# Attention and routed experts on one core: PSUM banks in rotation with a release semaphore each, another order of the engines' pieces, and softmax reciprocals spread by TensorE

**Profiler page.** How to read it: one execution, slowest core, us unless ns; L and a number is a source line. 1 busy time by engine, 2 the same in 40 slices (tenths; PEclk the granted TensorE clock), 3 DMA queues, 4 the chain that set the end, 5 groups by cost and what they waited for, 6 DMA issues and landing times.

```text
span 848.9 us, 13242 instructions
## 1 busy us (share of the span) xinstructions
PE 659.7 (78%) x4306; PEld 440.6 (52%) x4306; DVE 570.5 (67%) x1274; ACT 459.7 (54%) x1400; POOL 246.8 (29%) x214
## 2 busy tenths in 40 slices
PE   7476767886768788976687886777778798999993
PEld 3243334553444356534443564444345548999993
DVE  2749989989588697886886888669963341443432
ACT  2477778889437468874465678647763011111110
POOL 0053431024262310322633000101100124666653
PEclk9777798997776999967679998678889889999998
DMA  3695039200003933000049072001000037877630
GB/s 129 154 327 151 26 70 217 39 1 0 1 26 77 184 56 64 1 0 1 26 100 179 14 194 67 1 1 39 19 1 1 25 104 240 269 256 259 250 122 1
DMA packets 54500, 78.33 MB, mean 92 GB/s; under 512 B 10231, under 2 KB 41725, under 8 KB 52608
## 3 DMA queue, kind: packets, MB, share of 16 engines
q1 hardware_dynamic: 45728, 64.50, 28.5%
q10 hardware_dynamic: 4880, 6.16, 2.6%
q0 software_dynamic: 3824, 6.83, 2.5%
HBM read 58.06 MB, written 22.15 MB: 94 GB/s over the span
## 4 chain that ended last, share of the span: by engine, by line
PE 44%; DVE 28%; ACT 15%; issue 6%; POOL 3%; DMA 2%; ACTq 1%; SPq 0%; POOLq 0%; DVEq 0%
ACT w_exp L1142 10%; PE wide_ps L1030 10%; DVE mneg L1364 9%; DVE w_exp L1387 6%; PE pv_ps L845 4%; PE wide_ps L807 3%; PE wide_ps L878 3%; PE wide_ps L780 3%; PE misc L925 2%; DVE diff L1387 2%; PE misc L1041 2%; PE pv_ps L1041 2%; PE misc L789 2%; PE s_ps L829 2%; PE misc L953 2%
## 5 line engine op out<-in xcount | busy, mean ns | idle before, releaser
L1142 ACT ACTIVATE w_exp<-wide_ps,mneg 128x256 f32<-128x256 f32 (+3 forms) x512 | 266.9, 554 | 164.4 <-DVE mneg L1364 163.4
L1364 DVE TENSOR_REDUCE mneg<-wide_ps 128x1 f32<-128x384 f32 (+3 forms) x352 | 208.8, 633 | 42.7 <-PE wide_ps L809 41.7
L807 PE MATMUL wide_ps<-w_exp 96*128 96x256 bf16 (+3 forms) x512 | 136.8, 343 | 37.1 <-ACT w_exp L1142 28.7
L1387 DVE SCALAR_TENSOR_TENSOR w_exp<-w_exp,ratio 128x128 f32<-128x128 f32 (+3 forms) x172 | 119.3, 719 | 2.1
L1142 ACT ACTIVATION_READ_ACCUMULATOR w_exp<-wide_ps,mneg 128x1 f32 x512 | 117.2, 229 | 0.0
L807 PEld LDWEIGHTS wide_ps<-w_exp 96*128 96x128 bf16 x512 | 50.4, 110 | 103.5 <-ACT w_exp L1142 49.2
L809 PE MATMUL wide_ps<-mask,identb 128*128 128x128 bf16 (+2 forms) x352 | 96.2, 273 | 0.0
L845 PE MATMUL pv_ps<-w_exp,work 128*32 128x128 f32 (+2 forms) x532 | 63.6, 356 | 34.7 <-ACT work L1154 19.7
L1030 PE MATMUL wide_ps<-tables,w_exp 128*128 128x128 f32 x736 | 87.6, 278 | 0.0
L1030 PEld LDWEIGHTS wide_ps<-tables,w_exp 128*128 128x128 f32 x736 | 85.7, 195 | 0.1
L829 PE MATMUL s_ps<-ident,w_exp 128*128 128x128 f32 x429 | 77.5, 306 | 5.7 <-DVE w_exp L1387 3.5
(11 more groups left out here) (166 smaller groups left out, 1155.7 us busy)
## 6 DMA issues: line engine op xcount, KB each, us to landing
w_exp<-w_up_in SPq DMA_DIRECT2D x23, 1024.0 KB, 5.3
w_exp<-q_parts SPq DMA_DIRECT2D x96, 128.0 KB, 5.8
slot_tokens<-x ACTq DMA_DIRECT2D x1, 4864.0 KB, 31.9
work<-x_in SPq DMA_DIRECT2D x8, 512.0 KB, 8.1
w_exp<-w_down_in SPq DMA_DIRECT2D x8, 512.0 KB, 8.7
q_parts<-w_exp SPq DMA_DIRECT2D x6, 512.0 KB, 6.7
w_exp<-k_parts SPq DMA_DIRECT2D x18, 128.0 KB
gated_rows<-work SPq DMA_DIRECT2D x4, 512.0 KB, 6.4
```

The lines of the kernel that those rows point to most:

```text
L807: nc.tensor.matmul(o[:, n], q_stack[0:KROWS, qt, (2 * g + s) * 4 + r + n, :], k_stack[0:KROWS, b % 2, 2 * g + s, 0:qt + 1, :], start=(n == ...
L1142: ins = nc.scalar.activation(probs[:, K % NPROB, s, n * w:(n + 1) * w], ring(v)[:, n * w:(n + 1) * w], ACT.Exp, bias=mneg[:, (2 * K + s) % ...
L1364: nc.vector.tensor_reduce(out=mneg[:, (2 * K + s) % 6, 0:heads], in_=ring(v)[:, 0:heads * w].rearrange("p (r k) -> p r k", r=heads), axis= ...
L1387: ins = nc.vector.scalar_tensor_tensor(diffs[K % NDIFF][:, here], probs[:, K % NPROB, 1, here], ratio[:, pair, K % 2, n:n + 1], probs[:, K ...
```

**Old kernel.**

| | before |
|---|---|
| median of three runs | 848.89 us (846.95 to 850.22) |
| profiled execution | 850.68 us, span 848.9 us |
| TensorE busy | 659.7 us (78%) |
| VectorE busy | 570.5 us (67%) |
| ScalarE busy | 459.7 us (54%) |
| GpSimd busy | 246.8 us (29%) |
| chain that ended last | PE 44%, DVE 28%, ACT 15%, issue 6%, POOL 3% |

**Computes.**

```python
q1, q2, k1, k2 = rope(...)                    # halves of x @ Wq, x @ Wk
a1 = softmax(q1 @ k1.T * scale + causal); a2 = softmax(q2 @ k2.T * scale + causal)
out = (a1 - lam * a2) @ v                     # per head
out = (out - mean(out, (time, channel))) * rsqrt(var(out) + EPS) * gn_w + gn_b
x = layernorm(x + (out * 0.8) @ Wo)
e = argmax(x @ router_w.T); gate = sigmoid(max logit)
routed = expert_e(x * gate)                   # silu(g) * u, then down
shared = silu_mul(x @ shared_gate_up) @ shared_down
return layernorm(x + routed + shared)
```

**Modification.**

- The PSUM tensors `wide_ps`, `s_ps` and `misc` become one tensor of seven banks. Four rotate among the scores and the query and key projections, three among the turned differences and all other tasks. Each bank has its own semaphore; a use waits for the bank's previous use, whatever engine released it.
- ScalarE's step takes the lagging copy of the turned difference first. VectorE's step is split: the reciprocals stand between the two maxima, the ratio behind the second, with a semaphore between ratio and difference.
- GpSimd's broadcast copy of the reciprocals goes. TensorE multiplies an identity with the reciprocals broadcast to 32 columns, four key groups by four, straight into the bank.
- The statistics and the centring are cut into more tasks, and the table of tasks, the steps of the next batch's rotary pieces and casts, and the tail are ordered anew.
- The experts behind the tail use the same banks under other names.

```diff
-put(FIRST, 15, "end", ("denom", 1, 0))
-put(FIRST, 18, "end", ("stat", 0, 0))
+put(FIRST, 16, "mid", ("denom", 1, 0))
+put(FIRST, 19, "end", ("stat", 0, 0))
+put(FIRST, 20, "mid", ("stat", 1, 0))
 put(FIRST, 20, "end", ("bias", 0, 0))
-put(FIRST, 31, "end", ("denom", 2, 0))
-put(FIRST, 35, "end", ("residual", 0, 0))
+put(FIRST, 30, "mid", ("denom", 2, 0))
+put(FIRST, 37, "end", ("residual", 0, 0))
...
-put(MIDDLE, 3, "end", ("denom", 3, 1), ("prep", 3, 0))
-put(MIDDLE, 4, "end", ("prep", 4, 0))
+put(MIDDLE, 3, "end", ("prep", 3, 0))
+put(MIDDLE, 4, "end", ("denom", 3, 1), ("prep", 4, 0))
 put(MIDDLE, 5, "end", ("prep", 5, 0))
 put(MIDDLE, 6, "end", ("prep", 6, 0))
-put(MIDDLE, 7, "end", ("denom", 0, 0), ("stat", 1, 1), ("prep", 7, 0))
-put(MIDDLE, 8, "end", ("mean", 0, 1))
-put(MIDDLE, 10, "end", ("var", 0, 1))
+put(MIDDLE, 7, "end", ("denom", 0, 0), ("stat", 2, 1), ("stat", 3, 1), ("prep", 7, 0))
+put(MIDDLE, 9, "end", ("mean", 0, 1))
+put(MIDDLE, 10, "mid", ("centre", 0, 1), ("centre", 1, 1))
+put(MIDDLE, 11, "mid", ("var", 0, 1))
...
-put(MIDDLE, 18, "end", ("retake", 1, 1), ("project", 3, 1), ("x2", 2, 1), ("stat", 0, 0))
+put(MIDDLE, 18, "end", ("stat", 0, 0), ("retake", 1, 1), ("x2", 2, 1))
+put(MIDDLE, 19, "mid", ("project", 3, 1), ("stat", 1, 0))
...
-DVE_STEP = ("max0", "max1", "sums", "diff", "out", "tasks")
-ACT_STEP = ("first", "second", "lagging", "tasks")
+DVE_STEP = ("max0", "invert", "max1", "ratio", "diff", "out", "tasks")
+ACT_STEP = ("lagging", "first", "second", "tasks")
...
-RING = 4
-RING_USES = [("start", 0, k) for k in range(8)] + [("prep", 0, arg) for name, arg, _ in HEAD if name == "prep"]
+SCORE_KINDS = ("bank", "start", "prep")
+BANK_TASKS = MISC_TASKS + ("late_gate", "late_up", "late_down", "last_gate", "last_up", "last_down")
+SCORE_SLOTS, OTHER_SLOTS = (0, 1, 2, 3), (4, 5, 6)
+NSLOT = len(SCORE_SLOTS) + len(OTHER_SLOTS)
+
+
+def task_uses(name, arg, b):
+
+    if name == "prep":
+        return [("prep", b, arg)]
+    if name == "drain" and NALL + arg - LAG_TURN < NALL:
+        return [("turn", NALL + arg - LAG_TURN, 0)]
+    return [(name, b, arg)] if name in BANK_TASKS else []
+
+
+USES = [("start", 0, k) for k in range(8)]
+for _name, _arg, _ in HEAD:
+    USES += task_uses(_name, _arg, 0)
 for _b in range(B):
     for _k in range(NG):
         for _piece in PE_STEP:
             if _piece in ("bank0", "bank1"):
-                RING_USES.append(("bank", _b, 2 * _k + int(_piece == "bank1")))
+                USES.append(("bank", _b, 2 * _k + int(_piece == "bank1")))
+            elif _piece == "turn" and _b * NG + _k >= LAG_TURN:
+                USES.append(("turn", _b * NG + _k - LAG_TURN, 0))
             elif _piece in ("mid", "end"):
-                RING_USES += [("prep", _b, arg) for name, arg, _ in tasks_at(_b, _k, _piece) if name == "prep"]
-
-RING_AT = {use: i + 1 for i, use in enumerate(RING_USES)}
+                for _name, _arg, _back in tasks_at(_b, _k, _piece):
+                    USES += task_uses(_name, _arg, _b - _back)
+for _name, _arg, _back in TAIL:
+    USES += task_uses(_name, _arg, B - 1 - _back)
+
+
+FILLED = [u for u in USES if u[0] in ("start", "prep", "bank")]
+RING_AT = {use: i + 1 for i, use in enumerate(FILLED)}
+SLOT_OF, TURN_OF = {}, {}
+_taken = {i: 0 for i in range(NSLOT)}
+_at = {"score": 0, "other": 0}
+for _use in USES:
+    _kind = "score" if _use[0] in SCORE_KINDS else "other"
+    _slots = SCORE_SLOTS if _kind == "score" else OTHER_SLOTS
+    _slot = _slots[_at[_kind] % len(_slots)]
+    _at[_kind] += 1
+    _taken[_slot] += 1
+    SLOT_OF[_use], TURN_OF[_use] = _slot, _taken[_slot]
+SLOT_USES = dict(_taken)
...
-PREP_FIRST = [-4, -4, -3, -3, 5, 6, 8, 9, 11, 12, 14, 16, 17, 18, 20, 22, 24, 26]
-PREP_LATER = [4, 5, 7, 8, 10, 11, 13, 14, 16, 17, 18, 20, 21, 23, 24, 26, 27, 28]
-CAST_FIRST = [(0, 0, 0), (9, 1, 0), (12, 0, 1), (18, 1, 1), (21, 0, 2), (25, 1, 2)]
-CAST_LATER = [(9, 0, 0), (14, 1, 0), (17, 0, 1), (22, 1, 1), (25, 0, 2), (28, 1, 2)]
+PREP_FIRST = [-5, -5, -5, -4, 5, 6, 8, 9, 11, 11, 13, 16, 18, 18, 20, 22, 23, 26]
+PREP_LATER = [5, 7, 8, 9, 11, 11, 12, 14, 16, 17, 17, 19, 21, 23, 23, 25, 27, 29]
+CAST_FIRST = [(0, 0, 0), (7, 1, 0), (12, 0, 1), (18, 1, 1), (18, 0, 2), (25, 1, 2)]
+CAST_LATER = [(9, 0, 0), (15, 1, 0), (20, 0, 1), (22, 1, 1), (27, 0, 2), (28, 1, 2)]
...
-        s_ps = ctx.enter_context(nc.psum_tensor("s_ps", [P, 2, T], F32))
-        wide_ps = ctx.enter_context(nc.psum_tensor("wide_ps", [P, 4, T], F32))
-        late_ps = wide_ps[:, 0:2]
-        up_ps = wide_ps[:].rearrange("p (u h) t -> p u h t", u=2)
+        banks_ps = ctx.enter_context(nc.psum_tensor("banks_ps", [P, NSLOT, T], F32))
         pv_ps = ctx.enter_context(nc.psum_tensor("pv_ps", [P, T], F32))
-        misc = ctx.enter_context(nc.psum_tensor("misc", [P, T], F32))
-        far = misc[:]
+        up_ps = banks_ps[:, 0:4].rearrange("p (u h) t -> p u h t", u=2)
+        s_ps, misc = banks_ps[:, 4:6], banks_ps[:, 6]
...
-        def ring(v):
-            return wide_ps[:, (v - 1) % RING]
+        def bank_of(*use):
+
+            return banks_ps[:, SLOT_OF[use]]
+
+        def freed_by(*use):
+
+            return freed[SLOT_OF[use]]
+
+        def await_freed(engine, *use):
+
+            engine.wait_ge(freed[SLOT_OF[use]], TURN_OF[use])
+
+        def take_slot(engine, *use):
+
+            if TURN_OF[use] > 1:
+                engine.wait_ge(freed[SLOT_OF[use]], TURN_OF[use] - 1)
+            return bank_of(*use)
...
-                v = bank_at(b, k, s)
-                pe.wait_ge(ring_done, v - RING)
                 w = (qt + 1) * P
-                o = ring(v)[:, 0:heads * w].rearrange("p (n k) -> p n k", k=w)
+                o = take_slot(pe, "bank", b, 2 * k + s)[:, 0:heads * w].rearrange("p (n k) -> p n k", k=w)
...
-                if K >= 2:
-                    pe.wait_ge(diff_taken, K - 1)
+                here = take_slot(pe, "turn", K, 0)
                 w = (qt + 1) * P
                 for n in range(heads):
                     for kt in range(qt + 1):
                         at = n * w + kt * P
-                        last = nc.tensor.transpose(s_ps[:, K % 2, at:at + P], diffs[K % NDIFF][:, at:at + P], ident[:])
+                        last = nc.tensor.transpose(here[:, at:at + P], diffs[K % NDIFF][:, at:at + P], ident[:])
...
-                    pe.wait_ge(diff_taken, KV * (J + 1))
+                    await_freed(pe, "turn", KV * (J + 1) - 1, 0)
                     if j == 0:
-                        pe.wait_ge(far_done, values_at[b])
+                        await_freed(pe, "v", b, 0)
...
-                here = far
-                v = other.next()
-                if v > 1:
-                    pe.wait_ge(far_done, v - 1)
...
-                    pe.wait_ge(denom_wide, b * QT + arg + 1)
+                    pe.wait_ge(denom_ready, b * QT + arg + 1)
                     for r in range(4):
-                        last = nc.tensor.transpose(here[:, r * P:(r + 1) * P], denomT[:, r * P:(r + 1) * P], ident[:])
+                        for g in range(KV):
+                            last = nc.tensor.matmul(here[g * DV:(g + 1) * DV, r * P:(r + 1) * P], inv1[:, arg % 2, g, r:r + 1].to_broadcast([P, DV]), ident[:],
+                                                    start=True, stop=True)
...
-                    nc.scalar.copy(denomT, far).then_inc(far_done, 1)
+                    if b * QT + arg > 0:
+                        act.wait_ge(out_taken, b * QT + arg)
+                    nc.scalar.copy(denomT, here).then_inc(freed_by(name, b, arg), 1)
...
-                ins.then_inc(ring_done, 1)
+                ins.then_inc(freed_by("bank", b, 2 * k + s), 1)
...
-                elif name == "denom":
-                    pool.wait_ge(denom_ready, b * QT + arg + 1)
-                    if b * QT + arg > 0:
-                        pool.wait_ge(out_taken, b * QT + arg)
-                    nc.gpsimd.tensor_copy(denomT.rearrange("p (r g d) -> p r g d", r=4, g=KV),
-                                          inv1[:, arg % 2].rearrange("p g r -> p r g").unsqueeze(3).to_broadcast([P, 4, KV, DV])).then_inc(denom_wide, 1)
...
-            def compare(K):
+            def invert(K):
 
                 b, k, qt, r, heads, g = group(K)
                 pair = K // 2 % 2
-                dve.wait_ge(ring_done, bank_at(b, k + 1, 1))
+                await_freed(dve, "bank", b, 2 * k + 3)
                 nc.vector.reciprocal(inv2[:, pair, :, 0:heads], total2[:, pair, :, 0:heads]).then_inc(sums_inverted, 1)
                 if k + 1 in LAST_G:
                     nc.vector.reciprocal(inv1[:, qt % 2], total1[:, qt % 2]).then_inc(denom_ready, 1)
-                dve.wait_ge(sums_inverted, K // 2 + 1)
-                c.link(nc.vector.scalar_tensor_tensor(ratio[:, pair, :, 0:heads], total1[:, qt % 2, g:g + 2, r:r + heads], neglam[:],
-                                                      inv2[:, pair, :, 0:heads], ALU.mult, ALU.mult))
```

(139 more changed lines are left out.)

124 lines of the change are left out of this document (55 added, 69 removed).

**Estimate beforehand.** No engine was taken as full; the order in which three in-order queues release one another was said to cost the time. Half of 69 us of TensorE's waits, 34 us, plus 3 us, off 849 gave 812 us, range 784 to 840.

**Effect.** The edit saved 5.0% of the run time.

The kernel after takes 805.73 us (804.47 to 807.35), the one before 848.64 us: ratio 0.9496, interval 0.947 to 0.9522, 43 us less. The forecast was 812 us, 784 to 840.

The account below looks back on a forecast made before the run.

Parts of the forecast that it names:

- two removed waits of TensorE: TensorE's waits for ScalarE's difference copy (52.5 us) and GpSimd's reciprocal copy (16.4 us): 69 us, half reaching the end, 34 us.
- the rest: Three PSUM banks in rotation and the removed wait behind VectorE's ratio: some 3 us more saved.
- The copy behind the exponentials: ScalarE's step: copying the turned difference first removes 52.5 us of TensorE's waits before the value matmuls; half reaches the end.
- The reciprocals: Reciprocals bypass GpSimd, for whose copy TensorE waits 16.4 us; half reaches the end; narrow matmuls should run four at a time.
- The rotation: Three rotating banks: gate, up and projection no longer queue for one; with the wait behind the ratio, some 3 us.
- strongest way to the other side: ScalarE's exponentials wait for TensorE's turn, whose bank VectorE frees late; scores held too, 859 us; slower given 0.08.

**Why the total was right while its terms were off.**

The kernel went from 848.6 to 805.7 us, and 812 us had been forecast, as the sum of 34 us for two removed waits of TensorE and 3 us for the rest. Two causes carry most of the 43 us. First, TensorE no longer stops behind ScalarE's copy of the turned difference: moving this copy ahead of the exponentials, alone on the kernel before, gives 827.3 us, 21.3 us less. Second, the turned differences and the tasks rotate through three PSUM banks: taken out of the finished kernel this costs 26.2 us, and in the kernel with the old table of tasks 17.1 us. Which is the larger depends on the kernel it is tried in, as the copy put back behind the exponentials in the finished kernel costs only 11.4 us. Put together one after another in one order, with the old table:

| step | time | difference |
|---|---|---|
| kernel before | 848.6 us | |
| ScalarE copies first | 827.3 us | -21.3 |
| reciprocals through TensorE, VectorE's split, single semaphores (statistics in halves) | 813.5 us | -13.9 |
| three banks in rotation for turns and tasks | 796.4 us | -17.1 |
| new table of tasks and tail (the kernel after) | 805.7 us | +9.4 |

- **The copy behind the exponentials.** The forecast: 52.5 us of TensorE's waits ahead of the value matmuls, half of it reaching the end, 26 us. The wait fell to 2.2 us. The copy alone gave 21.3 us, and undone in the finished kernel it cost 11.4 us. The wait and its cause were read rightly; "half" was a little high, and its reason, that VectorE can take up only part of what is freed, is not what the trace shows first. With the copy moved alone, TensorE's wait for ScalarE's exponentials to free a bank for the next scores grew from 28.7 to 54.2 us, so half of the removed wait came back at another place in the same queue. VectorE had no more work than TensorE to begin with: 117.5 and 117.6 us busy in one stretch of 150 us. ScalarE now waits too, 63.7 us before the copies until TensorE has turned the difference. On the other side TensorE's busy time up to the last row maximum fell from 439.4 to 430.8 us for the same matmuls, with the granted clock at 0.85 where it was 0.83. No term of the forecast stood for that; how far the clock accounts for it was not separated.
- **The reciprocals.** The forecast: half of 16.4 us, 8 us. Putting GpSimd's copy and four transposes back into the kernel with the old table and rotating banks cost 11.9 us, with 21.7 us of TensorE's waits. So nearer three quarters than half of the 16.4 us was gained. That the narrow matmuls overlap was right: 16 tiles of them keep TensorE busy for 18.9 us, against 11.3 us of transposes. The trace shows each of the 256 narrow matmuls as two, 512 in all. One takes 293 ns on average, and a transpose 305 ns, yet per instruction the busy time is 37 ns for the narrow ones and 176 ns for the transposes. The Trainium skill, "TensorEngine Tiling (Array Packing)", section "Key Properties", says that different tiles of the array can load weights and multiply in parallel; the trace agrees, with 18.9 us for 512.
- **The rotation: the step that failed by size.** The forecast counted 3 us for it together with the wait behind VectorE's ratio, as "a gate, an up and a projection no longer queue for one bank" seemed to touch only VectorE's wait at the projection's addition. No measured wait stood behind the 3 us. Giving the tasks one bank again costs 17.1 us with the old table and 26.2 us with the new. The price of a held bank isn't its own wait alone. TensorE stops at the task's first matmul until VectorE or ScalarE has read the task before; everything behind it in TensorE's queue, the transposes of the turned differences too, stops with it. With fixed banks and the new table ScalarE waited 100.0 us at its copies, with rotation 63.7; with the old table 59.8 and 39.0. How the 17.1 us divide between this and the shorter waits at the addition, 21.8 to 11.5 us, was not taken apart.
- **The table: the step that was missing.** No term of the sum stood for it. The old table in the new kernel runs in 796.4 us, 9.4 us less than the new one: 16.5 us less up to the last row maximum, 6 us more behind it. The forecast's strongest way to the other side was that ScalarE's exponentials stand behind a turn (the transposes of one difference) whose bank VectorE frees late, at 859 us. That happens, but it is far smaller. The two turns that wait for the projection's addition do so for 10.0 us in all, in the second and third batch. The new table puts the fourth projection in the middle of step 19, straight ahead of a turn.

The lines of the kernel after around the first of these two waits, TensorE and then VectorE (start, duration, engine and operation, in brackets the idle time before and who ended it):

```profile
230.19 1.03 PE L838 MATMUL banks_ps<-wo_now,work 128*128 128x256 f32 x4
...
232.13 0.22 PE L856 MATMUL banks_ps<-mask,identb 128*128 128x128 bf16 x1
237.34 0.87 PE L875 MATMUL banks_ps<-ident,w_exp 128*128 128x128 f32 x3 [4.99 <-DVE y L1510]
```
```profile
231.26 2.44 DVE L1434 SCALAR_TENSOR_TENSOR w_exp<-w_exp,ratio 128x384 f32<-128x384 f32 x1
233.63 0.68 DVE L1444 TENSOR_TENSOR work<-pv_ps,work 128x512 f32<-128x512 f32 x1
234.34 0.75 DVE L1482 BATCH_NORM_STATS2 chan<-work 128x6 f32<-128x256 f32 x2
235.01 0.40 DVE L1522 TENSOR_SCALAR x<-y,mv,rstd 128x256 f32<-128x256 f32 x1
235.32 1.01 DVE L1404 TENSOR_REDUCE mneg<-banks_ps 128x1 f32<-128x384 f32 x2
236.26 0.60 DVE L1434 SCALAR_TENSOR_TENSOR w_exp<-w_exp,ratio 128x384 f32<-128x384 f32 x1
236.78 0.41 DVE L1510 TENSOR_TENSOR y<-banks_ps,work 128x256 f32<-128x256 f32 x1
```

The projection (L838) is done at 231.2 us. VectorE reads its bank at 236.8, behind a subtraction, an output tile, statistics and two maxima, and the turn (L875) that comes round to this bank starts only then. How the 16.5 us divide over such places, over the 8.9 us that VectorE's subtractions take longer with the new table (186.9 against 178.0 us busy), and over the 25 us that ScalarE waits longer for the turns (63.7 against 39.0), was not taken apart.

So 37 us of forecast and 43 us of measurement agree in part by compensation: the rotation brought 14 us more than its 3, the reciprocals 4 us more than their 8, the table took 9 us that were nobody's, and the copy brought 5 us less than its 26. That the total came out close was in that sense luck. The 13.9 us of the second row of the table are probably mostly the reciprocals, which brought 11.9 us in the kernel with rotation. VectorE's split and the single semaphores were not tried alone, and some 2 us are left for both. The split has a price of its own: the reciprocals, now between the two maxima, wait 16.5 us for ScalarE's sums, where it was 5.4 before and 7.4 with the copy moved alone. The time behind the last maximum is 222.2 us before and 215.2 after. It falls this far only with the new table, the rotation and the copy first together: with any of the three undone it is 220 to 222 us.

**What to carry to other kernels.**

When several engines with fixed queues pass work in a ring, put the short piece that another engine waits for ahead of the long pieces of the same step, and look afterwards for whom this engine itself now waits. Expect part of the removed wait to come back at the next place where the freed engine meets the same partner: of some 50 us removed here, 25 came back. A single buffer for many small tasks costs more than the waits at its own line, as all that stands behind the task in the filling engine's queue is late too. Sharing buffers in rotation can mend that without more memory: here it is seven banks before and after. When a change moves a schedule and a mechanism together, run the mechanism with the old schedule: here the new order of tasks alone took back 9.4 us of what the rest had brought.

**What the runs showed of the hardware.**

The same subtraction of VectorE, 128 x 384 fp32 with two inputs in SBUF, took 0.60 us at 236.26 us and 2.44 us at 231.26 us of the kernel after. GpSimd's lines of this stretch (start, duration) show why:

```profile
231.17 2.12 POOL L571 TENSOR_TENSOR w_exp<-w_exp 128x1024 bf16<-128x1024 f32 x1
238.25 0.54 POOL L1311 TENSOR_TENSOR rstd<-mv,halfneg 128x1 f32<-128x1 f32 x1 [4.96 <-DVE mv L1515]
```

The long one begins 0.09 us after a GpSimd instruction of 2.12 us and ends 0.4 us after it; the short one meets none. It is not one case: of the 64 subtractions of 128 x 384 in this kernel, the 43 that overlap no GpSimd instruction take 0.60 to 0.62 us, the 21 that do 0.61 to 2.97. VectorE's ratio instruction, of 2 to 8 columns, takes 211 ns in the median and up to 2444 ns in the kernel after. The Trainium skill, "SBUF — State Buffer", section "Who interferes with whom", says that a VectorE instruction with two SBUF inputs contends with a GpSimd instruction that reads SBUF, and calls the ports that the two share an exclusive lock; the trace agrees, with 1.84 us more for this one. Where GpSimd's pieces fall therefore bears on how long VectorE's subtractions take. The two groups of this shape with the new table, then with the old one (busy us, mean ns):

```profile
L1434 DVE SCALAR_TENSOR_TENSOR w_exp<-w_exp,ratio 128x384 f32<-128x384 f32 x43 | 37.2, 865 | 0.8
L1434 DVE SCALAR_TENSOR_TENSOR diff<-w_exp,ratio 128x384 f32<-128x384 f32 x21 | 21.6, 1027 | 0.4
```
```profile
L1425 DVE SCALAR_TENSOR_TENSOR w_exp<-w_exp,ratio 128x384 f32<-128x384 f32 x43 | 32.3, 751 | 0.7
L1425 DVE SCALAR_TENSOR_TENSOR diff<-w_exp,ratio 128x384 f32<-128x384 f32 x21 | 16.5, 787 | 0.4
```

The number that overlap is nearly the same, 21 and 22 of 64, but their median is 1.56 us with the new table and 0.75 with the old. All subtractions together take 181 to 188 us in the three kernels with the new table and 171 to 178 in the five with the old one.
